# Whole-width output and down products, with the shifted residual added in two half-row sums

## The edit

The two products are made for all 128 output features in one matmul per piece, 256 columns each, with both halves of the features at the same column. The sum on VectorE takes the shift over: one instruction for rows 0 to 63, one for rows 64 to 127 at the next column. An output product goes from 8 matmuls to 4 and a down product from 6 to 3; the 16 sums go from one instruction to two. The lists, banks and waits are as they were.

```diff
--- before.py
+++ after.py
@@ -304,10 +304,6 @@
 
             return ((slice(0, 64), X[0:64, u % SEQS, 0:L]), (slice(64, 128), X[64:128, u % SEQS, 1:L + 1]))
 
-        def residual(name, u):
-
-            return ps[:, bank_of[name, u], 0:L + 1], X[:, u % SEQS, 0:L + 1]
-
         def full(name, u):
             return ps[:, bank_of[name, u], :]
 
@@ -540,10 +536,8 @@
                 if u == 0:
                     pe.wait_ge(sig["consts_set"], 1)
                 for c in range(PAIRS):
-                    for half in range(2):
-                        f, o = slice(64 * half, 64 * half + 64), 1 - half
-                        last = mm(ps[f, bank_of["wo_mm", u], 0:L + 1], wos[:, u // SEQS, c, f], oT[:, u % 2, c, o:o + L + 1],
-                                  start=(c == 0), stop=(c == PAIRS - 1))
+                    last = mm(seq("wo_mm", u), wos[:, u // SEQS, c, :], oT[:, u % 2, c, 1:L + 1],
+                              start=(c == 0), stop=(c == PAIRS - 1))
                 last.then_inc(sig["wo_mm"], 1)
 
 
@@ -589,10 +583,8 @@
 
                     n = m + (k == 2)
                     pe.wait_ge(sig[f"c_act{k}"], u + 1)
-                    for half in range(2):
-                        f, o = slice(64 * half, 64 * half + 64), 1 - half
-                        last = mm(ps[f, bank_of["c_down", u], 0:L + 1], w2s[0:n, u // SEQS, k, f], gel[0:n, u % 2, k, o:o + L + 1],
-                                  start=(k == 0), stop=(k == 2))
+                    last = mm(seq("c_down", u), w2s[0:n, u // SEQS, k, :], gel[0:n, u % 2, k, 1:L + 1],
+                              start=(k == 0), stop=(k == 2))
                 last.then_inc(sig["c_down"], 1)
 
             step = {"mod_mm": lambda u: mod_mm(u, "mod_mm", range(2)), "gate_mm": lambda u: mod_mm(u,
@@ -1141,8 +1133,9 @@
 
             def residual_attn(u):
                 dve.wait_ge(sig["wo_mm"], u + 1)
-                product, x = residual("wo_mm", u)
-                v.tensor_tensor(x, product, x, ALU.add).then_inc(sig["x_attn"], 1)
+                for rows, x in halves(u):
+                    last = v.tensor_tensor(x, seq("wo_mm", u)[rows], x, ALU.add)
+                last.then_inc(sig["x_attn"], 1)
 
 
             def c_first(u):
@@ -1177,8 +1170,9 @@
 
             def residual_ffn(u):
                 dve.wait_ge(sig["c_down"], u + 1)
-                product, x = residual("c_down", u)
-                v.tensor_tensor(x, product, x, ALU.add).then_inc(sig["x_ffn"], 1)
+                for rows, x in halves(u):
+                    last = v.tensor_tensor(x, seq("c_down", u)[rows], x, ALU.add)
+                last.then_inc(sig["x_ffn"], 1)
 
             def output(b):
                 dve.wait_ge(sig["x_ffn"], UNITS - SEQS + b + 1)
```

## The computation

```python
def shift_token(t):
    t1, t2 = jnp.split(t, 2, axis=-1)
    t2 = jnp.pad(t2, ((0, 0), (1, 0), (0, 0)))[:, :-1]
    return jnp.concatenate([t1, t2], axis=-1)

def _layer(x, wqkv, qs, ksc, wo, lg, lb, w1, b1, w2, b2):
    ...
    h = shift_token(x)
    qkv = h @ wqkv
    ...
    o = local_attention(q, k, v)
    o = o.transpose(0, 2, 1, 3).reshape(b, n, INNER)
    x = x + o @ wo
    h = shift_token(x)
    ...
    h = a * jax.nn.gelu(g, approximate=False)
    x = x + h @ w2 + b2
    return x
```

## Where the time went without the edit

| | before |
|---|---|
| time, median of 3 (us) | 212.59 (212.12 to 212.72) |
| the profiled execution: its time (us) | 212.45 |
| the profiled execution: its span on the slowest core (us) | 210.7 |
| spans of the eight cores (us) | 209.2 to 210.7 |
| busy, TensorE matmul | 192.0 us, 91% |
| busy, TensorE weight load | 147.3 us, 70% |
| busy, VectorE | 177.7 us, 84% |
| busy, ScalarE | 174.6 us, 83% |
| busy, GpSimd | 93.1 us, 44% |
| output product, narrow (64 features) | 128 matmul records, 15.7 us busy |
| chain that ended last | PE 70%, DVE 11%, ACT 10%, issue 5%, DMA 2% |

### One profiled run, no edit

One profiled execution on the slowest core, in us unless ns is written; L12 is line 12 of the kernel. 1 busy time (PEld: TensorE's weight loads), 2 busy tenths in 40 slices (PEclk: granted clock), 3 DMA queues, 4 the chain that ended last, 5 costly groups with the idle time before them and its releaser, 6 DMA issues.

```text
span 210.7 us, 5542 instructions; the slowest of 8 cores (209.2 to 210.7 us)
## 1 busy us (share of the span) xinstructions
PE 192.0 (91%) x1898; PEld 147.3 (70%) x1898; DVE 177.7 (84%) x394; ACT 174.6 (83%) x513; POOL 93.1 (44%) x79
## 2 busy tenths in 40 slices
PE   6897788988679999999999999988899999999992
PEld 6584566756557768877878877866677877967761
DVE  1776865889999989989888999999999778875595
ACT  5368977899999999599897879998986998978940
POOL 0001068719384778243581297176596562001000
PEclk9999957999999999999999999999999999999999
DMA  5896040001020002000100020200000200020012
GB/s 142 237 286 210 2 149 5 0 0 44 9 50 5 2 3 50 5 0 20 38 2 0 3 50 3 50 2 3 2 3 0 53 5 0 3 50 3 0 35 71
DMA packets 5278, 8.38 MB, mean 40 GB/s; under 512 B 1025, under 2 KB 3074, under 8 KB 5250
## 3 DMA queue, kind: packets, MB, share of 16 engines
q1 hardware_dynamic: 5106, 7.63, 13.3%
q10 hardware_dynamic: 144, 0.39, 0.6%
HBM read 5.40 MB, written 0.52 MB: 28 GB/s over the span
## 4 chain that ended last, share of the span: by engine, by line
PE 70%; DVE 11%; ACT 10%; issue 5%; DMA 2%; DVEq 0%; SPq 0%; ACTq 0%
PE ps L545 7%; PE ps L510 6%; PE ps L469 5%; PE ps L501 5%; PE ps L594 4%; PE ps L526 4%; PE ps L569 3%; PE ps L447 3%; PE ps L530 2%; ACT prob L741 2%; PE ps L449 2%; PE ps L448 2%; PE ps L570 2%; PE ps L571 2%; DMA x_row<-in_x 2%
## 5 line engine op out<-in xcount | busy, mean ns | idle before, releaser
L741 ACT ACTIVATE prob<-ps,nmax 128x128 f32<-128x128 f32 x128 | 45.1, 398 | 2.2 <-PE ps L510 1.3
L1270 POOL TENSOR_TENSOR qk_u<-qk_u,rn 128x512 f32<-128x512 f32 x27 | 28.4, 1073 | 26.4 <-DVE rn L1053 26.4
L741 ACT ACTIVATION_READ_ACCUMULATOR prob<-ps,nmax 128x1 f32 x128 | 30.6, 239 | 0.0
L1274 POOL TENSOR_TENSOR prob<-prob,lrec 128x1024 f32<-128x1024 f32 x13 | 24.6, 1897 | 10.3 <-DVE lrec L1074 9.5
L1262 POOL TENSOR_TENSOR qk_u<-qk_u,qk_w 128x1024 f32<-128x1024 f32 x10 | 23.7, 2374 | 7.0 <-DVE qk_w L1105 7.0
L1093 DVE TENSOR_TENSOR qk_u<-ps,rot 128x1024 f32<-128x1024 f32 x16 | 19.5, 1219 | 2.9 <-ACT qk_sq L687 2.8
L1067 DVE TENSOR_REDUCE nmax<-ps 128x8 f32<-128x1024 f32 x16 | 19.5, 1217 | 1.7 <-PE ps L501 1.7
L1105 DVE TENSOR_TENSOR qk_w<-ps,rot 128x512 f32<-128x512 f32 x32 | 20.4, 680 | 0.0
L687 ACT ACTIVATE qk_sq<-ps 128x1024 f32<-128x1024 f32 x16 | 16.8, 1057 | 3.3 <-PE ps L449 3.3
L469 PE MATMUL ps<-idf,qk_u 128*128 128x128 f32 x128 | 18.1, 277 | 1.4 <-DVE qk_w L1105 0.8
L1035 DVE TENSOR_REDUCE ss<-qk_sq 128x16 f32<-128x1024 f32 x16 | 19.2, 1203 | 0.1
(11 more groups left out here) (151 smaller groups left out, 514.4 us busy)
## 6 DMA issues: line engine op xcount, KB each, us to landing
V<-V SPq DMA_DIRECT2D x16, 128.0 KB, 2.3
wq<-in_wqkv SPq DMA_DIRECT2D x2, 768.0 KB, 6.9
w1s<-in_w SPq DMA_DIRECT2D x2, 341.0 KB, 10.6
x_row<-in_x SPq DMA_DIRECT2D x4, 128.0 KB, 4.2
X<-in_xT SPq DMA_DIRECT2D x1, 512.0 KB, 6.4
wos<-in_wo SPq DMA_DIRECT2D x1, 512.0 KB, 7.8
outT<-X SPq DMA_DIRECT2D x4, 128.0 KB, 2.0
wmods<-in_wmod ACTq DMA_DIRECT2D x1, 384.0 KB, 3.1
```

What stands on the lines that cost most here:

```text
L741: last = f(prob[:, t, h, :], ps[:, bank_of[f"s_mm{t}", u] + h // 4, o], ACT.Exp, bias=nmax[:, t, h:h + 1], accum_out=lsum[:, t, h:h + 1])
L1270: g.tensor_tensor(x, x, r, ALU.mult).then_inc(sig[f"{'qk'[which]}_unit{t}"], 1)
L1274: g.tensor_tensor(prob[:, t], prob[:, t], lrec[:, t, :].unsqueeze(2).broadcast_to([128, HEADS, 128]), ALU.mult).then_inc(sig[f"s_norm{t}"], 1)
```

## Expected

The prediction took TensorE to bound the kernel where the change acts. It summed -3.6 (TensorE) + 0.9 (tail) + 0.5 (mean products) + 0.4 (135 to 150 us) = -1.8 us, to 210.8 us, between 209.5 and 212.7 us.

## Measured

Change in run time: +1.6%.

The changed kernel took 216.55 us (median of 4 runs, 216.02 to 217.36), the kernel before 212.64 us beside it (212.12 to 212.72). The ratio is 1.0157, with a 95% interval of 1.0115 to 1.0198: slower, where a gain of 1.8 us was forecast. In the profiled execution the spans of the eight cores went from 209.2 to 210.7 us up to 212.8 to 214.0 us.

A forecast was written before the change was run, and what follows sets the result against it.

The forecast's parts named there:

- TensorE bounds the kernel from 75 to 135 us and from 150 to 201 us.: Where the change acts: chain of waits almost unbroken on TensorE, at 20.00 us of 20 even where VectorE has 18.64.
- Two narrow passes cost what one wide pass does, and the change between them costs at the edges.: Output and down products: no slower by columns; edges of 0.17 and 0.15 us, 0.32 us given back per output block.
- TensorE gives 3.6 us.: Product blocks: eight output blocks give 2.6 us, five down blocks on the chain 1.0 us.
- 0.41 us more for each sum.: VectorE's 16 sums, each made in two half-row operations: 0.41 us more apiece, 6.6 us of work.
- Most falls behind TensorE; 1.8 us reaches the end.: VectorE's 6.6 us of added sum work: mostly hidden behind TensorE, with 0.9, 0.5 and 0.4 us on the path.
- 0.9 us in the tail by three sums: Tail: three sums add 1.2 us, less the 0.28 us for which VectorE waited for the last product.
- 0.4 us around 135 to 150 us: Stretch from 135 to 150 us, where ScalarE and VectorE set the pace: the sums cost 0.4 us.
- For mean products close behind a sum I had 0.5 us: Three units where the mean product follows the sum closely: the longer sums cost 0.5 us.
- The strongest way to the other side: TensorE gives nothing, and the sums' 1.8 us stay.: Edges cost the same with whole-width products, ending at 214.4 us; slower by over 0.3% had chance 0.11.

## Afterwards

### Why the prediction was wrong

The forecast was 210.8 us; 216.55 us was measured. The main cause is the doubled sums on VectorE, which reached the end with more than twice what was put down for them: VectorE set the pace from 125 to 145 us and in the tail, and in part ahead of 125 us. With narrow products and half-row sums the kernel took 216.97 us; with whole-width products and one sum of all rows (the shift left out) it took 210.81 us, beside 212.38 us for the kernel before. The gains and losses by stretch below are medians over the eight cores, counted from VectorE's first copy of the attention output (at 75 us on core 2 of the kernel before). They compare these two kernels with the kernel before.

- **"TensorE bounds the kernel from 75 to 135 us and from 150 to 201 us."** This step failed up to 135 us, and the sum hung on it; behind 150 us it held. It was read from a TensorE without gaps (20.00 us of 20) and a chain that stayed on it. The 18.64 us of 20 that were taken for VectorE's fullest are from 150 to 170 us; from 78 to 94 us it was busy for 15.54 us of 16, from 125 to 145 us for 19.31 of 20. The test is what happens when one of the two changes. In the 50 us up to the fourth output sum (125 us), faster products saved 0.5 us and longer sums cost 1.3 us. From 125 to 145 us it was 0.2 us against 1.2 us. From 145 to 194 us it was the other way, 1.1 us saved and on balance nothing lost. In the changed kernel the chain between 124 and 145 us lies on VectorE, and with the three blocks there (one output product and two down products, with their sums) as before it goes back to TensorE. The Trainium skill ("Perfetto Trace Analysis", section "Identifying the Most-Contended Engine") says that the busy share of matmuls is no good measure of how near TensorE is to its limit. The trace agrees: TensorE was busy for all 31.00 us from 94 to 125 us, and yet in the 50 us up to 125 us faster products brought 0.5 us of the 1.6 us that four output blocks and two down blocks hold (an estimate, 4 x 0.32 + 2 x 0.16 us).
- **"Two narrow passes cost what one wide pass does, and the change between them costs at the edges."** Right. The block went from 1.89 to 1.73 us, and the eight transposes behind it from 1.02 to 0.87 us. A down product went from 1.46 to 1.30 us, where 1.29 us was forecast. The Trainium skill ("TensorEngine Tiling (Array Packing)", section "Key Properties") says that a change of the tiling mode drains TensorE. The trace agrees in so far as each change between 64 and 128 columns cost about 0.15 us.
- **"TensorE gives 3.6 us."** Too large: 2.0 us reached the end with whole sums. Of that 0.5 us came in the 50 us up to the fourth output sum, 0.2 us in the next 20 us, 1.1 us in the 49 us behind, and 0.2 us in the tail. The gain per block was there in all these stretches, but most of it reached the end only from 145 to 194 us, where VectorE had 7.7 us of gaps.
- **"0.41 us more for each sum."** Undersized: the halves took 0.85 us against 0.42, 0.43 us more. And the next full-height instruction lost its overlap, 0.03 us behind the end instead of 0.08 us ahead of it, so 0.54 us. The trace of the kernel before already had two half-row operations at 0.97 us against 0.43 us for a whole sum, 0.54 us apart, though these were of another kind.
- **"Most falls behind TensorE; 1.8 us reaches the end."** This is the term that turned the sign. The sums alone cost 4.4 us. I had 0.9 us in the tail by three sums; it was 2.1 us. The first down sum of the last four counts too: the up product of the last unit, some steps behind it, waited 1.18 us for VectorE, where it had waited 0.07 us. With the four down blocks of the tail as before, the changed kernel got 1.7 us back; the 0.4 us left lies, by the trace, at the last output sum, for which the mean product behind it then waited 0.34 us. I had 0.4 us around 135 to 150 us, and the stretch from 125 to 145 us cost 1.2 us. For mean products close behind a sum I had 0.5 us; in the changed kernel three of them waited 0.8 us in all, only one of them ahead of 125 us, where the sums cost 1.3 us.
- **"The strongest way to the other side: TensorE gives nothing, and the sums' 1.8 us stay."** The direction came true, by the other term: TensorE did give, and the sums cost more than twice what I had put down.

Which waits in the first 50 us carry the 1.3 us was not isolated by a run of its own. The starts of VectorE's instructions with narrow products and half sums place it: 0.5 us right behind the first output sum, where VectorE was nearly full, and 0.8 us between 25 and 47 us from the first attention copy on. The whole times also hold the scatter of the cores' starts, so the 3.9 us between the two medians is not all the change's; the schedule from the first attention copy on accounts for 3.0 us of it.

### What to carry to other kernels

Where two engines both run without gaps, a busy share of 100% on one doesn't make the other free. Add up the other engine's own gaps, in short stretches. From 125 to 145 us VectorE had 0.7 us of gaps, three sums brought 1.6 us more work (3 x 0.54), and 1.2 us was lost; from 145 to 194 us it had 7.7 us, and three sums cost nothing. But the sum of the gaps is no safe bound: from 78 to 125 us VectorE had 4.2 us of gaps, five sums brought 2.7 us, and 1.3 us was lost all the same. A narrow product that puts its output where one full-height VectorE instruction can use it may be worth its edges: here about 0.3 us of TensorE per output block against 0.54 us of VectorE. In a serial tail, count every instruction that stands ahead of a wait, not just those behind the last product.

### What the runs showed of the hardware

- Rows didn't count in VectorE's time for these sums: 64 rows by 256 columns took 0.42 us, and 128 rows by 257 columns 0.42 us too. Cutting the sum by rows doubled it.
- Full-height VectorE instructions around the sum overlapped by 0.08 us; between the half of rows 0 to 63 and that of rows 64 to 127 there was a pause of 0.01 to 0.02 us, and 0.03 us from the second half to the next instruction. No run here isolates the cause. The trace agrees with the Trainium skill ("VectorE: DVE Perf Modes", section "Two Vector instructions with no wait between them"), by which an instruction that starts in another group of 32 partitions than the last one that read or wrote the same memory is held until every earlier one has finished: the first half was not held (0.08 us early), the second half and the instruction behind it were.
